# Query and key features ordered by halves, one query product instead of two, and the rotated sine product turned by ScalarE

### What does this kernel compute?

```python
def rotate_half(x):                      # x: ..., 16 features of one head
    x1, x2 = jnp.split(x, 2, axis=-1)
    return jnp.concatenate([-x2, x1], axis=-1)

q = (xn @ Wq.T).reshape(B, S, H, DK)     # H = 8 heads of DK = 16; k, v alike
q = q * cos + rotate_half(q) * sin
k = k * cos + rotate_half(k) * sin
kv = einsum('bshd,bshe->bhde', k, v)
num = einsum('bshd,bhde->bshe', q, kv) * scale + v.sum(1)
den = einsum('bshd,bhd->bsh', q, k.sum(1)) * scale + S
o = (num / den + lepe_conv(v)) * (xn @ Wg.T)
x = x + o @ Wo.T
# then: layernorm, softmax gate over 8 experts, top 2,
# out += silu(y @ w1[e] + b1[e]) @ w2[e] + b2[e], weighted
```

### What does the change do?

The features of q and k are reordered on the host, first halves of all heads in partitions 0 to 63, second halves in 64 to 127 (`BY_HALF`); the head mask and the tables follow. The permuted copy of Wq is gone, and with it the second query product. VectorE multiplies the one query product by cosine and by the rolled sine table, one after the other, now ahead of shifts and placing. ScalarE copies the sine product into `q_t` with its two halves of partitions exchanged, at the end of its step. GpSimd adds behind the seventh scatter instead of ahead of the first. The cosine product has two buffers.

```diff
-N_PROJ = 5
+N_PROJ = 4
+HALF = P // 2
-        q_c = sa("q_c", [P, S])
+        q_c = [sa(f"q_c{i}", [P, S]) for i in range(2)]
         q_s = sa("q_s", [P, S])
+        q_t = sa("q_t", [P, S])
...
 # TensorE
                     project(qp[:, 0:512], 0, par, "q_psum")
-                    project(qp[:, 512:1024], 1, par, "qp_psum")
...
 # ScalarE, after the copy of the gate at the end of its step
+                if on(i, 0):
+                    after(act, "q_sin", b + 1)
+                    after(act, "q_rot", b)
+                    nc.scalar.copy(q_t[0:HALF, :], q_s[HALF:P, :])
+                    nc.scalar.copy(q_t[HALF:P, :], q_s[0:HALF, :]).then_inc(s["q_turned"], 1)
...
 # GpSimd
-                if on(i, 0):
-                    after(pool, "q_sin", b + 1)
-                    after(pool, "num_psum", b - 1)
-                    nc.gpsimd.tensor_tensor(qrot[par][:], q_c[:], q_s[:], ALU.add).then_inc(s["q_rot"], 1)
                 if on(i, 4):
                     to_experts(f, 0, range(SUB - 1 if on(i, 0) else SUB))
                 if on(i, 0):
...
                     if on(i, 4):
                         to_experts(f, 0, range(SUB - 1, SUB))
                         to_experts(f, 1, range(SUB - 1))
+                    after(pool, "q_turned", b + 1)
+                    after(pool, "num_psum", b - 1)
+                    nc.gpsimd.tensor_tensor(qrot[par][:], q_c[par][:], q_t[:], ALU.add).then_inc(s["q_rot"], 1)
                     if on(i, 4):
                         to_experts(f, 1, range(SUB - 1, SUB))
...
 # VectorE
                     after(dve, "q_psum", b + 1)
-                    after(dve, "q_rot", b)
-                    nc.vector.tensor_tensor(q_c[:], qp[:, 0:512], cosT, ALU.mult)
+                    after(dve, "q_rot", b - 1)
+                    nc.vector.tensor_tensor(q_c[par][:], qp[:, 0:512], cosT, ALU.mult)
+                    after(dve, "q_turned", b)
+                    nc.vector.tensor_tensor(q_s[:], qp[:, 0:512], sinT, ALU.mult).then_inc(s["q_sin"], 1)
+                    if has_ln(i - 1):
+                        shifts(i)
                     if on(i, 4):
                         place(i - 4)
-                    if has_ln(i - 1):
-                        shifts(i)
-                    after(dve, "qp_psum", b + 1)
-                    nc.vector.tensor_tensor(q_s[:], qp[:, 512:1024], sinT, ALU.mult).then_inc(s["q_sin"], 1)
...
                     def halves(v, t):
-                        return v.rearrange("p j (h t e) -> p j h t e", h=H, t=2)[:, :, :, t, :]
+                        return v[:, :, t * HALF:(t + 1) * HALF]
...
 # host
+BY_HALF = np.arange(D).reshape(H, 2, DK // 2).transpose(1, 0, 2).reshape(-1)
-        "w_proj": np.concatenate([wq.T, wq[rot].T, wg.T, wk.T, wv.T], axis=1),
+        "w_proj": np.concatenate([wq[BY_HALF].T, wg.T, wk[BY_HALF].T, wv.T], axis=1),
```

More of the change, by code:

```diff
@@ L271, in build @@
             st1_ready st2_ready mv1_ready mv2_ready ve_ready ln_log ln_rs nb_ready xn_ready xnT_psum xnTh_ready xnTl_ready
-            q_psum qp_psum q_sin q_rot kvp_psum k_sin ktok_ready vtok_ready conv_psum g_psum g_saved
+            q_psum q_sin q_turned q_rot kvp_psum k_sin ktok_ready vtok_ready conv_psum g_psum g_saved
             kv_psum vs_psum v_row v_low v_ends ks_masked num_psum rden_ready att_ready a_tr o_ready
@@ L515, in keys_values @@
                     dst = kvp[:, 2 * j * D:2 * (j + 1) * D]
-                    nc.tensor.matmul(dst, xnT_h[par][:, rows], wproj_h[:, 3:5, :], start=True, stop=False)
-                    nc.tensor.matmul(dst, xnT_h[par][:, rows], wproj_l[:, 3:5, :], start=False, stop=False)
-                    last = nc.tensor.matmul(dst, xnT_l[par][:, rows], wproj_h[:, 3:5, :], start=False, stop=True)
+                    nc.tensor.matmul(dst, xnT_h[par][:, rows], wproj_h[:, 2:4, :], start=True, stop=False)
+                    nc.tensor.matmul(dst, xnT_h[par][:, rows], wproj_l[:, 2:4, :], start=False, stop=False)
+                    last = nc.tensor.matmul(dst, xnT_l[par][:, rows], wproj_h[:, 2:4, :], start=False, stop=True)
                 return last
@@ L596, in step @@
                     after(pe, "vtok_ready", c + 1)
-                    nc.tensor.matmul(kvp[:, 0:D], xsum[o][:].to_broadcast([P, P]), wproj[:, 4, :], start=True, stop=True).then_inc(s["vs_psum"], 1)
+                    nc.tensor.matmul(kvp[:, 0:D], xsum[o][:].to_broadcast([P, P]), wproj[:, 3, :], start=True, stop=True).then_inc(s["vs_psum"], 1)
                     after(pe, "ktok_ready", c + 1)
@@ L652, in step @@
                         after(pe, "x2_ready", i - 1)
-                    project(GW[:], 2, par, "g_psum")
+                    project(GW[:], 1, par, "g_psum")
                 if on(i, -1):
@@ L1169, in split_convolution @@
                 dve.wait_ge(s["late_in"], 16)
-                nc.vector.tensor_tensor(wconv[:], lrows, wproj[:, 4:5, :].to_broadcast([P, TAPS, D]),
+                nc.vector.tensor_tensor(wconv[:], lrows, wproj[:, 3:4, :].to_broadcast([P, TAPS, D]),
                                         ALU.mult).then_inc(s["wsplit"], 1)
@@ L1477, in rope_tables @@
     sign = np.where(np.arange(DK) < DK // 2, -1.0, 1.0).astype(np.float32)
-    cos = np.tile(np.cos(emb).astype(np.float32), (1, H))
-    sin = np.tile(np.sin(emb).astype(np.float32) * sign[None, :], (1, H))
+    cos = np.tile(np.cos(emb).astype(np.float32), (1, H))[:, BY_HALF]
+    sin = np.tile(np.sin(emb).astype(np.float32) * sign[None, :], (1, H))[:, BY_HALF]
     return cos, sin
@@ L1487, in head_masks @@
     each = (head[:, None] == np.arange(H)[None, :]).astype(np.float32)
-    return np.concatenate([full, each], axis=1) * np.float32(DK ** -0.5)
+    return (np.concatenate([full, each], axis=1) * np.float32(DK ** -0.5))[BY_HALF]
 def constants():
@@ L1498, in constants @@
     return {
-        "cos_t": cos.T, "sin_t": sin.T, "head_mask": head_masks(), "ident": np.eye(P, dtype=f),
+        "cos_t": cos.T, "sin_t": np.roll(sin, HALF, axis=1).T, "head_mask": head_masks(), "ident": np.eye(P, dtype=f),
         "tables_k": np.stack([cos, sin]).reshape(2, SUB, P, D).transpose(2, 0, 1, 3),
@@ L1519 @@
     g = {n: np.asarray(v) for n, v in inputs.items()}
-    rot = np.arange(D).reshape(H, 2, DK // 2)[:, ::-1].reshape(-1)
     wq, wk, wv, wg = (g[f"L0_attn_{n}"] for n in ("Wq", "Wk", "Wv", "Wg"))
```

### Where does the old version spend its time?

How to read it: one execution, slowest core, us unless ns; L and a number is a source line. 1 busy time by engine, 2 the same in 40 slices (tenths; PEclk the granted TensorE clock), 3 DMA queues, 4 the chain that set the end, 5 groups by cost and what they waited for, 6 DMA issues and landing times.

```text
span 518.4 us, 10045 instructions
## 1 busy us (share of the span) xinstructions
PE 478.7 (92%) x2680; PEld 396.3 (76%) x2680; DVE 432.0 (83%) x1427; ACT 311.8 (60%) x709; POOL 318.7 (61%) x303
## 2 busy tenths in 40 slices
PE   1999999999999999978899999999999989899992
PEld 0878888888888888856576688888888868778771
DVE  5879998888888989876686788888888979698995
ACT  3454554444444444346788677777777767677762
POOL 1122177777777777777066002888888887777753
PEclk9999999999999999966899899999999999999997
DMA  8835999978999811185269877999999998998955
GB/s 254 266 112 180 371 347 333 343 269 310 342 339 339 303 45 44 40 288 169 81 225 337 291 272 253 289 288 289 287 289 286 303 322 290 323 308 311 319 186 154
DMA packets 63816, 134.74 MB, mean 260 GB/s; under 512 B 8208, under 2 KB 22928, under 8 KB 58768
## 3 DMA queue, kind: packets, MB, share of 16 engines
q1 hardware_dynamic: 51984, 116.78, 63.6%
q0 software_dynamic: 11776, 17.32, 13.3%
HBM read 29.82 MB, written 63.09 MB: 179 GB/s over the span
## 4 chain that ended last, share of the span: by engine, by line
PE 35%; DMA 7%; SPq 2%; issue 2%; DVE 2%; ACT 1%; POOL 1%; POOLq 0%; ACTq 0%; DVEq 0%
DMA wst<-wres 5%; PE kvp L500 4%; PE kvp L502 4%; PE kvp L501 4%; PE qp L502 3%; PE qp L500 3%; PE qp L501 3%; PE kv L500 3%; PE kv L502 3%; PE kv L501 3%; PE gate_wo L495 2%; PE conv L495 2%; ACT yo L865 1%; DMA rows_out<-yo 1%; DVE hl L1457 1%
## 5 line engine op out<-in xcount | busy, mean ns | idle before, releaser
L920 POOL DMA_INDIRECT rows_in<-yrow,slots x128 | 124.9, 975 | 52.9 <-issue 36.1
L1457 DVE TENSOR_TENSOR hl<-hf,hh 128x512 fp32r<-128x512 f32 x156 | 110.4, 708 | 10.9 <-ACT hh L883 5.8
L879 ACT ACTIVATE hf<-qp,wst 128x512 f32<-128x512 f32 x104 | 72.2, 695 | 41.0 <-PE qp L502 35.0
L1455 DVE CAST hh<-hf 128x512 fp32r<-128x512 f32 x144 | 66.7, 463 | 20.0 <-ACT hf L879 19.5
L963 POOL DMA_INDIRECT yrow<-rows_out,slots x40 | 41.4, 1035 | 48.7 <-DMA rows_out<-yo 36.4
L979 POOL DMA_INDIRECT xres<-rows_out,slots x32 | 50.4, 1576 | 9.8 <-issue 9.8
L500 PE MATMUL qp<-xT_h,wst 128*128 128x512 f32 x104 | 46.4, 446 | 6.1 <-DMA wst<-wres 4.1
L766 ACT ACTIVATE yrow<-xres,nb,rs 128x128 f32<-128x128 f32 x64 | 26.4, 483 | 40.6 <-DVE nb L1146 40.6
L929 POOL TENSOR_TENSOR qrot<-q_c,q_s 128x512 f32<-128x512 f32 x16 | 20.4, 1275 | 49.0 <-DVE q_s L1204 49.0
L879 ACT ACTIVATE hf<-kvp,wst 128x512 f32<-128x512 f32 x52 | 36.0, 693 | 21.4 <-PE kvp L502 20.2
L865 ACT ACTIVATE yo<-gate_wo,wv 128x128 f32<-128x128 f32 x156 | 44.2, 371 | 1.1 <-PE gate_wo L495 1.1
(11 more groups left out here) (223 smaller groups left out, 1348.0 us busy)
## 6 DMA issues: line engine op xcount, KB each, us to landing
wst<-wres SPq DMA_DIRECT2D x39, 1030.5 KB, 5.4
rows_out<-tail SPq DMA_DIRECT2D x28, 1280.0 KB
xg<-rows_in SPq DMA_DIRECT2D x39, 272.0 KB
rows_out<-yo SPq DMA_DIRECT2D x39, 256.0 KB, 3.0
wraw<-in_w_experts SPq DMA_DIRECT2D x8, 512.0 KB, 4.5
out_x<-xres SPq DMA_DIRECT2D x16, 256.0 KB
rows_in<-tail SPq DMA_DIRECT2D x11, 272.0 KB, 3.1
rows_in<-yrow,slots POOLq DMA_INDIRECT x128
```

The lines of the kernel that those rows point to most:

```text
L879: nc.scalar.activation(hf[n % N_H][:], hbank(t, c), ACT.Silu, bias=b_part(wst[t % NBUF], c, 1)).then_inc(s["h_silu"], 1)
L920: nc.gpsimd.indirect_dma_start(rows_in, bass.IndirectOffsetOnAxis(ap=slots[:, f, k, j:j + 1], axis=0), rows_of(f)[:, j, :], None).then_inc ...
L1455: nc.vector.tensor_copy(hh[n % N_H][:], hf[n % N_H][:]).then_inc(s["h_high"], 1)
L1457: nc.vector.tensor_tensor(hl[n % N_H][:], hf[n % N_H][:], hh[n % N_H][:].bitcast(F32), ALU.subtract).then_inc(s["h_low"], 1)
```

### How long did it take before?

| what | value |
|---|---|
| median of 3 runs | 518.89 us (518.66 to 519.09) |
| profiled execution, its own time / span | 520.53 us / 518.4 us |
| TensorE busy | 478.7 us (92%) |
| VectorE busy | 432.0 us (83%) |
| ScalarE busy | 311.8 us (60%) |
| GpSimd busy | 318.7 us (61%) |
| mean granted TensorE clock | 0.971 |

### Did it help?

The edit cost 0.81% of the run time.

The changed kernel takes 523.57 us (median of 20 runs), beside 518.90 us for the kernel before in as many. The ratio is 1.0081, with a 95% interval of 1.0062 to 1.0100: slower by 0.8%. The profiled execution took 524.21 us, its span is 522.1 us, with a mean granted clock of 0.975. It lies 3.7 us over the span of before.

The account below looks back on a forecast made before the run. The prediction took TensorE to set the 13.22 us attention step, with GpSimd longest after the change. Twelve steps gaining 0.7 us (8.4) plus four gaining 0.5 (2.0) made 10.4: 518.9 to 508.5 us, range 505.5 to 513.

Parts of the forecast that it names:

- TensorE sets the step, so its 0.70 us come off: Attention steps of 13.22 us: TensorE bounds them, so removing the second query product saves 0.70 us of TensorE per step.
- The sine product comes 0.9 us earlier and no longer holds up the numerator product: Attention step: the sine product stands 0.9 us earlier on VectorE, removing the numerator product's 0.20 us wait for it.
- The addition still ends some 0.5 us ahead of the numerator product: Attention step: GpSimd's query addition, moved behind the seventh scatter, still ends some 0.5 us before the numerator product wants it.
- GpSimd waits no more, and a step comes to about 12.5 us: Steps with scatters: GpSimd loses its 0.76 us wait and becomes the longest of three loops, about 12.5 us a step.
- The strongest: Rival: addition arrives behind the numerator product, wait passes round TensorE, VectorE, GpSimd; step 13.4 us, kernel 521 us; no separate chance.
- The weaker one: Rival: the three engine loops jostle at 12.9 us a step, kernel 514 us; no separate chance given.
- GpSimd's work is unchanged, and where it stands only matters for its own order: Attention step: GpSimd's work stays at 12.46 us with its addition moved behind the seventh scatter.
- ScalarE has 60 of 117 us free, so two copies cost nothing: Attention stage: ScalarE gains two half copies, about 1.2 us, where it has 60 of 117 us free.
- 0.5 us gained each: The four early attention steps, without scatters, gain about 0.5 us each, 2.0 us together.
- The expert stage starts that much earlier: Expert stage: same work as before, starting earlier by what the attention stage gains, about 10.4 us in all.

### Why was the prediction wrong?

The measured outcome, 0.8% slower where 2% faster was forecast, has two sides. The expected gain was not there to be had from TensorE: with the second query product alone taken out of the kernel before, 0.70 us of TensorE a step brought 0.09 us. And two costs came in that were not seen. The first, and the largest term against the kernel before, is the place of ScalarE's two copies ahead of work that VectorE waits for: with the copies earlier in three steps, and nothing else changed, the kernel ran at 1.0016 of before (0.9981 to 1.0051) instead of 1.0081 (1.0062 to 1.0100). The second is that GpSimd's moved addition and its scatters hold up small VectorE operations: with one of these (a cast) gone and another (the scaling of a mask) put in a form that is not held, the kernel ran at 0.9942 (0.9907 to 0.9978).

A step is here the time from one key addition of GpSimd to the next; a steady step is one behind the seventh key addition. Against the forecast, the four steps between the first five key additions lost 3.7 us where 2.0 were to be gained, and the eleven steps behind them gained 0.95 us where 0.7 us each, 7.7 in all, were to be gained.

**"TensorE sets the step, so its 0.70 us come off."** Wrong, and the first step that failed. In the kernel before, TensorE was busy for 115.5 of 117 us and waited only 0.20 us a step for VectorE, and this was read as a step that TensorE sets by itself. It was a ring of two engines: 3.33 us through VectorE, from the mask of the key-value product over the cosine product and the placing of tokens to the end of the sine product, and then 9.88 us of TensorE, from the numerator product that waits for it to the next key-value product. The second query product lay on TensorE beside VectorE's 3.33 us, and filled a wait. With it taken out of the kernel before and nothing else changed, the kernel ran at 1.0001 of before and the steady step at 13.14 us instead of 13.23; the wait for the sine product grew from 0.20 to 0.81 us. VectorE's wait of 0.88 us for the key-value product, read as slack, is what each engine of such a ring shows.

**"The sine product comes 0.9 us earlier and no longer holds up the numerator product."** Right; this is the part that shortens the ring. In the changed kernel the way from the mask to the numerator product fell from 3.33 to 2.75 us. But it did not fall as far as the sine product would have let it, since the numerator product then followed GpSimd's addition, at 146.41 behind an end at 146.02.

**"The addition still ends some 0.5 us ahead of the numerator product."** Wrong: the addition, which now stands behind seven scatters, is what the numerator product waits for. In nine steady steps it starts 0.36 to 0.46 us behind the addition's end, while its distance from TensorE's own product ahead of it varies by over 0.4 us.

**"GpSimd waits no more, and a step comes to about 12.5 us."** Wrong by half a microsecond: 12.96 us. GpSimd went on waiting 0.75 us a step, for the slots. The slots did come later, as was seen. But two VectorE operations on the way to them were held up besides: `nb`, a small operation for the layernorm, until the addition had ended (about 0.4 us instead of 0.15), and the cast of the slots, on 8 columns, until the eighth scatter had ended (0.41 instead of 0.17). One round is then GpSimd's own: the addition ends at 146.02, the held cast at 147.14, the next scatter starts at 147.92, and behind seven scatters and two additions the next addition ends at 158.97, 12.95 us in all. That is GpSimd's 12.46 us, in which that gap counts with its usual 0.30 us, and 0.45 us more. With the cast gone, and the scaling of the mask, which the addition would then have met, put in a form that is not held, the gap was 0.47 us, the steady step 12.61 us, and the kernel ran at 0.9942 of before. The forecast named two ways to miss. The strongest, an addition that comes behind the numerator product and a wait that passes round three engines, has the direction right, but with a step of 13.4 us and without the holding up. The weaker one, three loops that jostle at 12.9 us, is nearest to the steady step of 12.96 us; its total of 514 us was missed by what happened outside the steady steps.

**"GpSimd's work is unchanged, and where it stands only matters for its own order."** This was assumed and is the cost that was missed. GpSimd's addition and scatters hold up some VectorE operations until they end, and the change moves the addition against VectorE's order. While the addition slid from its first place to its steady one it passed over an operation on 8 columns that scales a mask by a scalar: 1.98 us instead of 0.22, one step of 14.79 us. With the cast alone taken away it stayed on that operation, in every step, and the kernel ran at 1.0351. With the same 8 columns made by a product with a PSUM operand, and the cast in place, the step of 14.79 us fell to 13.38; the total, at 1.0064 (1.0019 to 1.0109), cannot be told from that of the changed kernel.

The Trainium skill, in "SBUF — State Buffer", section "Who interferes with whom", says that VectorE and GpSimd share one pair of SBUF ports as an exclusive lock, that VectorE's copies, casts and scalings by a scalar can take it, that an operation with both tensor inputs in SBUF contends with a GpSimd instruction that reads SBUF, and that one with at most one SBUF input does not, outside the modes in which copies, casts and scalings take the pair. The traces agree in each class: the cast (0.41 us for 0.17), the scaling (1.98 for 0.22) and `nb` with two SBUF inputs (1.63 for 0.15 in the last step) were held, while `q_c`, `q_s` and the 8 columns with a PSUM operand were not (0.69, 0.68 and 0.16 us). The same section says that the one that issues first has the pair. The measurement is less kind to VectorE: its scaling was due at 90.40, in a scatter, 0.66 us ahead of the addition that began at 91.06, and it ended only behind that addition. Where a scaling came 0.83 us ahead of the addition's start (117.96), also in a scatter, it took its usual 0.23 us. Whether the rest of the scatter held it or the addition had the pair ahead of its recorded start, the traces do not tell.

**"ScalarE has 60 of 117 us free, so two copies cost nothing."** Right for the steady steps and wrong for the first four, where "0.5 us gained each" became 0.93 us lost each. The copies took 0.62 us each as estimated. But at the end of ScalarE's step they stand ahead of the casts of the experts' weights, for which VectorE then waited 1.74 us instead of 0.33 in the second step. Without the copies (which leaves out the turning) the way over the first four steps fell from 53.69 to 49.39 us and the ratio from 1.0081 to 0.9992. Even then these steps are only 0.6 us shorter in all than the 49.99 us of before, where 2.0 were forecast. With the copies kept, but ahead of the copy of the values in the first three steps, the ratio was 1.0016, and the second and third step were 0.95 us shorter each. The place of the copies costs 4.3 us by the kernel without them, 3.7 us after what those steps gained. It is the largest single cost against the kernel before, and the main cause of the kernel being slower instead of level.

**"The expert stage starts that much earlier."** It starts 2.6 us later in the trace (238.34 us instead of 235.75). Half of that is made at the very end of the attention stage, where the last addition, behind seven scatters, is what the last numerator product waits for, 1.62 us. No run isolated this.

So the outcome adds up, in the two traces, to -1.4 us at the start, +3.7 us in the first four steps (ScalarE's order), +1.6 us in the step in which the addition passes over the scaling, -2.5 us in nine steady steps (a gain of 0.27 us each where 0.7 was forecast), +1.2 us in the hand-over to the expert stage and +1.1 us in that stage itself, which is within its spread (279.6 to 284.3 us over the kernels that compute the same thing). What stays open: how the kernel before would do with the cast gone and the scaling as a product with a PSUM operand, so how much of the 7 us between 1.0081 and 0.9942 makes good what the change brought, and how much the kernel before would gain too.

### What carries over to other kernels?

An engine that is busy 98% of a stage and waits 0.2 us in a step is not thereby the one that sets it: follow the ring of releases round one period, write down how long each engine's part is, and only what lies in those parts is worth removing. When an operation of GpSimd moves, look at which VectorE operations it will newly run beside; small casts, scalings by a scalar and operations with two SBUF inputs can stretch until it ends, and the profile books that as busy time. A step that is free on average may not be free in the first steps, where other work stands behind it in the same engine's order.

### What did the runs show of the hardware?

- A VectorE scaling of 128x8 elements took up to 1.99 us (0.22 alone) and ended 0.03 to 0.05 us after GpSimd's addition. It was held when it came due in a scatter, 0.43 to 0.66 us ahead of the recorded start of the addition behind that scatter; due 0.74 us ahead or more it took 0.23 us. The same values made with a PSUM operand took 0.16 us, due 0.42 to 0.66 us ahead.
- A VectorE operation with two SBUF operands (`nb`, 0.15 us) took 0.17 us in a scatter that another scatter followed (kernel before, 220.75), and 1.63 us in a scatter that the addition followed, due 0.32 us ahead of the addition's start (222.17).
- A scatter can hold a VectorE cast until it ends: due 0.55 us into a scatter, the cast of the slots took 0.41 us in the steady steps and ended 0.02 us ahead of the scatter's end (146.73 to 147.14). Due 0.25 us into one, in the kernel before, it took its usual 0.17 us (221.68, with the scatter from 221.43 to 222.39).
- Two engines that hold each other up can settle into a periodic pattern. Taking the held cast out of one of them gave one step of 12.59 us and then steps of 14.27 us for the rest of the stage.
- ScalarE copied 64x512 elements from partitions 64 to 127 to 0 to 63 in 0.62 us, and back in 0.62 us, a little more than a copy of 128x512 from PSUM to the same partitions (0.57 us).
